# One accumulator of expert rows in place of two, with an ordering wait where the expert changes

### Which function is being tuned?

```python
# x: the residual stream after the mixer, h: its modulated layer norm
topk_logits, topk_idx = top_k(h @ gate_w.T + gate_b, 4)        # 32 experts
topk_weight = softmax(topk_logits)
xt = repeat(h, 4)[argsort(flat_idx)]                           # rows sorted by expert
gate = minimum(ragged_dot(xt, w_gate) + b_gate, 7.0)
up = clip(ragged_dot(xt, w_up) + b_up, -7.0, 7.0)
outs = ragged_dot((up + 1) * gate * sigmoid(1.702 * gate), w_down) + b_down
x = x + gb * sum over the 4 experts of (outs * topk_weight)    # gb per batch
```

### What does the change do?

There is one sum, `acc_d`. Every addition goes to it. An addition waits for the one two slots before it, as before, and, by a flag from a new table `tab_w`, also for the one directly before it if that belonged to another expert (rows of one expert name different tokens). The flags are made in the routing stage and packed by four, and GpSimd reads one word for each group of four slots. The last stage reads one sum, in eight half batches in place of eight whole ones, and no longer adds.

```diff
@@ mixer: the store of the residual stream
-                        sp.dma_start(acc_d[0][(c - 1) * P:c * P, :], x2g[:, :]).then_inc(s_sx, 16)
+                        sp.dma_start(acc_d[(c - 1) * P:c * P, :], x2g[:, :]).then_inc(s_sx, 16)
@@ -1223,7 +1223,7 @@
     mod_d = nc.dram_tensor("mod_d", [BATCH, 7 * HID], F32, kind="Internal").ap()
     cum_d = nc.dram_tensor("cum_d", [UNITS, HEADS, 3, UT], BF16, kind="Internal").ap()
     h2_d = nc.dram_tensor("h2_d", [(NT + 1) * P, TOK], F32, kind="Internal").ap()
-    acc_d = [nc.dram_tensor(f"acc_d{i}", [(NT + 1) * P, HID], F32, kind="Internal").ap() for i in range(2)]
+    acc_d = nc.dram_tensor("acc_d", [(NT + 1) * P, HID], F32, kind="Internal").ap()
 
     with ExitStack() as whole:
         def sb(name, shape, dt=F32, ctx=whole):
@@ -1258,6 +1258,7 @@
         tab_f = sb("tab_f", [1, EXP], I32)
         tab_u = sb("tab_u", [1, GROUPS], I32)
         tab_s = sb("tab_s", [1, 1], I32)
+        tab_w = sb("tab_w", [1, GROUPS], I32)
         wr = sb("wr", [P, RAW, WEXP])
         w_in = [sem(f"w_in{i}") for i in range(RAW)]
         zeroed = sem("zeroed")
@@ -1308,6 +1309,7 @@
             packed = tb("packed", [1, GROUPS])
             packed_i = tb("packed_i", [1, GROUPS], I32)
             old = tb("old", [1, GROUPS], I32)
+            fresh = tb("fresh", [1, COLS])
             ev = tb("ev", [P, TK])
             ws = tb("ws", [P, NT])
             r_const = sem("r_const")
@@ -1369,10 +1371,7 @@
                 @block.sync
                 def _(sp):
                     sp.wait_ge(r_zero, 1)
-                    sp.dma_start(acc_d[0][NT * P:, :], zero[:, 0:HID]).then_inc(zeroed, 16)
-                    sp.dma_start(acc_d[1].rearrange("(n p) d -> p n d", p=P),
-                                 zero[:, 0:HID].rearrange("p (o d) -> p o d", o=1)
-                                 .broadcast_to([P, NT + 1, HID])).then_inc(zeroed, 16)
+                    sp.dma_start(acc_d[NT * P:, :], zero[:, 0:HID]).then_inc(zeroed, 16)
                     sp.dma_start(h2_d[NT * P:, :], zero[:, :]).then_inc(zeroed, 16)
                     sp.wait_ge(r_sum, TOPK)
                     sp.dma_start(h2_d[0:NT * P, HID:TOK].rearrange("(t p) e -> p t e", p=P),
@@ -1380,7 +1379,7 @@
                     for n in range(EARLY):
                         load_weights(sp, n)
                     sp.wait_ge(r_tokw, 16)
-                    sp.wait_ge(zeroed, 48)
+                    sp.wait_ge(zeroed, 32)
 
                 @block.scalar
                 def _(act):
@@ -1500,6 +1499,15 @@
                                                             in1=of_group(eid, first + 1), op0=ALU.mult, op1=ALU.add))
                         link(nc.vector.scalar_tensor_tensor(out=tab[:, :], in0=packed[:, :], scalar=float(EXP),
                                                             in1=of_group(eid, first), op0=ALU.mult, op1=ALU.add))
+                    link(nc.vector.memset(fresh[:, 0:1], 0.0))
+                    link(nc.vector.tensor_tensor(fresh[:, 1:], bank[3][0:1, 1:COLS], eid[:, 0:COLS - 1], ALU.not_equal))
+                    link(nc.vector.scalar_tensor_tensor(out=packed[:, :], in0=of_group(fresh, 1), scalar=float(EXP),
+                                                        in1=of_group(fresh, 0), op0=ALU.mult, op1=ALU.add))
+                    link(nc.vector.scalar_tensor_tensor(out=packed[:, :], in0=packed[:, :], scalar=float(EXP),
+                                                        in1=of_group(fresh, -1), op0=ALU.mult, op1=ALU.add))
+                    link(nc.vector.scalar_tensor_tensor(out=packed[:, :], in0=packed[:, :], scalar=float(EXP),
+                                                        in1=of_group(fresh, -2), op0=ALU.mult, op1=ALU.add))
+                    link(nc.vector.tensor_scalar(tab_w[:, :], packed[:, :], 16.0, None, ALU.mult))
                     link(nc.vector.tensor_scalar(packed_i[:, :], packed_i[:, :], 6, None, ALU.logical_shift_left))
                     link(nc.vector.tensor_tensor(tab_p[:, :], packed_i[:, :], old[:, :], ALU.bitwise_or))
                     link(nc.vector.tensor_copy(tab_f[:, :], cin[0:1, :]))
@@ -1553,6 +1561,7 @@
             y_made = sem("y_made")
             y_read = sem("y_read")
             may_write = sem("may_write")
+            may_add = sem("may_add")
             passed = sem("passed")
             landed = sem("landed")
 
@@ -1614,24 +1623,31 @@
                     def gather(s):
                         pool.indirect_dma_start(xg[s % 4][:, :], None, h2_d, rows(s)).then_inc(gathered[s % 4], 16)
 
-                    def add_rows(s):
+                    def add_rows(s, fresh):
                         if s >= 2:
                             pool.wait_ge(scattered[s % 2], 16 * (s // 2))
                             pool.sem_inc(may_write, 1)
+                        if s >= 3:
+                            pool.wait_ge(scattered[(s - 1) % 2], fresh + 16 * ((s - 1) // 2))
+                        elif s >= 1:
+                            pool.wait_ge(scattered[(s - 1) % 2], 16 * ((s - 1) // 2 + 1))
+                        pool.sem_inc(may_add, 1)
                         pool.wait_ge(y_read, s + 1)
-                        pool.indirect_dma_start(acc_d[s % 2], rows(s), yo[s % 4][:, :], None,
+                        pool.indirect_dma_start(acc_d, rows(s), yo[s % 4][:, :], None,
                                                 compute_op=ALU.add).then_inc(scattered[s % 2], 16)
 
                     for s in range(4):
                         gather(s)
 
                     def turn(g):
-                        for i in range(UNROLL * g, UNROLL * (g + 1)):
+                        word = pool.value_load(tab_w[0:1, g:g + 1], min_val=0, max_val=2 ** 20 - 1)
+                        for u in range(UNROLL):
+                            i = UNROLL * g + u
                             pool.wait_ge(w_set, i + 1)
                             pool.wait_ge(x_turned, i + 1)
                             gather(i + 4)
                             if i >= LAG:
-                                add_rows(i - LAG)
+                                add_rows(i - LAG, (word >> (5 * u)) & 16)
 
                     groups(pool, turn)
                     most = pool.value_load(tab_s[0:1, 0:1], min_val=16, max_val=32 * GROUPS)
@@ -1762,44 +1778,39 @@
                 return sb(name, shape, dt, cb)
 
             ya = [kb(f"ya{b}", [P, NQ, HID]) for b in range(BATCH)]
-            yb = [kb(f"yb{b}", [P, NQ, HID]) for b in range(BATCH)]
-            c_y = [sem(f"c_y{b}") for b in range(BATCH)]
+            c_y = [sem(f"c_y{b}_{i}") for b in range(BATCH) for i in range(2)]
             c_out = sem("c_out")
-            c_sum = sem("c_sum")
             c_done = sem("c_done")
 
-            def rows(t, b):
-                return t[b * SEQ:(b + 1) * SEQ, :].rearrange("(q p) d -> p q d", p=P)
+            def rows(t, b, i):
+                r0 = b * SEQ + 2 * i * P
+                return t[r0:r0 + 2 * P, :].rearrange("(q p) d -> p q d", p=P)
+
+            def half(t, b, i):
+                return t[b][:, 2 * i:2 * i + 2, :]
 
             with nc.Block() as block:
                 @block.sync
                 def _(sp):
                     for b in range(BATCH):
-                        sp.dma_start(ya[b][:, :, :], rows(acc_d[0], b)).then_inc(c_y[b], 16)
+                        for i in range(2):
+                            sp.dma_start(half(ya, b, i), rows(acc_d, b, i)).then_inc(c_y[2 * b + i], 16)
                     sp.wait_ge(c_out, 16 * 2 * BATCH)
 
                 @block.scalar
                 def _(act):
-                    for b in range(BATCH):
-                        act.dma_start(yb[b][:, :, :], rows(acc_d[1], b)).then_inc(c_y[b], 16)
                     for b in range(BATCH):
                         for i in range(2):
                             act.wait_ge(c_done, 2 * b + i + 1)
                             act.dma_start(out[b, 2 * i * P:2 * (i + 1) * P, :].rearrange("(q p) d -> p q d", p=P),
-                                          ya[b][:, 2 * i:2 * i + 2, :]).then_inc(c_out, 16)
+                                          half(ya, b, i)).then_inc(c_out, 16)
 
                 @block.vector
                 def _(dve):
-                    def half(t, b, i):
-                        return t[b][:, 2 * i:2 * i + 2, :]
-
                     dve.wait_ge(c_gb, 16 * BATCH)
                     for b in range(BATCH):
-                        dve.wait_ge(c_y[b], 32)
                         for i in range(2):
-                            nc.vector.tensor_tensor(half(ya, b, i), half(ya, b, i), half(yb, b, i), ALU.add).then_inc(c_sum, 1)
-                        for i in range(2):
-                            dve.wait_ge(c_sum, 2 * b + i + 1)
+                            dve.wait_ge(c_y[2 * b + i], 16)
                             nc.vector.tensor_tensor(half(ya, b, i), half(ya, b, i),
```

### What did one profiled run look like?

One profiled execution on the slowest core, in us unless ns is written; L12 is line 12 of the kernel. 1 busy time (PEld: TensorE's weight loads), 2 busy tenths in 40 slices (PEclk: granted clock), 3 DMA queues, 4 the chain that ended last, 5 costly groups with the idle time before them and its releaser, 6 DMA issues. The chain is left out here.

```text
span 1366.3 us, 21082 instructions
## 1 busy us (share of the span) xinstructions
PE 1182.3 (87%) x6583; PEld 715.7 (52%) x6583; DVE 869.8 (64%) x1629; ACT 618.4 (45%) x1329; POOL 466.0 (34%) x424
## 2 busy tenths in 40 slices
PE   5869998989989899999897447999999999999960
PEld 3636665666656656666554234445444444444430
DVE  3768778698687986978866483444444444444435
ACT  1566766757668576685665122222222222222210
POOL 4120341333323323142243222444444444444430
PEclk8979999999999999999997657999999999999985
DMA  6623322342224322342210267968897998755549
GB/s 210 223 67 102 80 86 70 106 117 63 80 76 122 90 69 86 87 111 64 79 42 33 85 238 295 325 143 242 258 354 218 314 292 235 182 96 95 91 80 368
DMA packets 101380, 204.12 MB, mean 149 GB/s; under 512 B 17517, under 2 KB 56703, under 8 KB 96275
## 3 DMA queue, kind: packets, MB, share of 16 engines
q1 hardware_dynamic: 77240, 148.07, 32.3%
q0 software_dynamic: 18848, 46.02, 16.0%
q10 hardware_dynamic: 5179, 8.61, 1.7%
HBM read 162.50 MB, written 40.17 MB: 148 GB/s over the span
## 5 line engine op out<-in xcount | busy, mean ns | idle before, releaser
L1664 PE MATMUL bank<-wr,xT 128*128 x672 | 303.0, 594 | 0.2 <-issue 0.2
L526 PE MATMUL bank<-hT,wring 128*128 128x256 f32 x1152 | 279.4, 394 | 8.3 <-ACT cv L706 5.7
L526 PEld LDWEIGHTS bank<-hT,wring 128*128 128x128 f32 x1152 | 219.6, 197 | 47.6 <-issue 11.1
L1622 POOL DMA_INDIRECT acc_d<-yo,idx x82 | 130.2, 1588 | 242.1 <-DVE yo L1753 242.1
L1664 PEld LDWEIGHTS bank<-wr,xT 128*128 128x128 f32 x672 | 127.8, 191 | 160.3 <-issue 160.3
L1731 DVE TENSOR_TENSOR gu<-bank,br 128x512 f32<-128x512 f32 x84 | 58.1, 692 | 219.8 <-PE bank L1664 219.8
L759 ACT ACTIVATE M<-bank 128x512 f32<-128x512 f32 x256 | 139.1, 600 | 102.3 <-PE bank L486 102.2
L1713 ACT ACTIVATE at<-bank 128x256 f32<-128x256 f32 x83 | 31.9, 384 | 338.3 <-PE bank L1671 338.3
L1183 DVE TENSOR_TENSOR M<-M,cbm 128x1024 f32<-128x1024 f32 x128 | 167.3, 1307 | 26.0 <-ACT M L764 24.8
L1680 PE MATMUL bank<-wr,at 128*128 x328 | 154.3, 593 | 0.0
L764 ACT ACTIVATE M<-M 128x512 f32<-128x512 f32 x256 | 148.3, 640 | 0.0
(11 more groups left out here) (244 smaller groups left out, 1647.0 us busy)
## 6 DMA issues: line engine op xcount, KB each, us to landing
wr<-in_wexp SPq DMA_DIRECT2D x32, 1536.0 KB, 9.3
wring<-in_w_in SPq DMA_DIRECT2D x72, 512.0 KB, 4.3
br<-in_bexp SPq DMA_DIRECT2D x32, 512.0 KB, 11.0
acc_d<-zero SPq DMA_DIRECT2D x1, 4352.0 KB, 13.6
x_in<-in_x SPq DMA_DIRECT2D x8, 512.0 KB, 4.0
x<-in_x SPq DMA_DIRECT2D x16, 256.0 KB, 3.1
acc_d<-x2g SPq DMA_DIRECT2D x16, 256.0 KB, 4.6
h_d<-h SPq DMA_DIRECT2D x16, 256.0 KB, 2.7
```

Of the source, the lines that this page charges most:

```text
L526: last = nc.tensor.matmul(t[:, side * UT:(side + 1) * UT], w[:, k, side * P:(side + 1) * P], hT[:, k, :], start=(k == 0), stop=(k == KH - 1))
L1622: pool.indirect_dma_start(acc_d[s % 2], rows(s), yo[s % 4][:, :], None, compute_op=ALU.add).then_inc(scattered[s % 2], 16)
L1664: product = nc.tensor.matmul(GUB[c][:, :], xT[c][:, k * P:(k + 1) * P], part(wr, rings[u + LAG], k * 2 * FF, 2 * FF), start=(k == 0), stop ...
```

### How fast was the old version?

| | us |
|---|---|
| three timed executions | 1370.62, 1371.8, 1367.21 (median 1370.62) |
| profiled execution | 1368.04 |
| its span in the profile | 1366.3 |
| routing, about | 780 to 825 |
| expert stage, first to last TensorE work | 833 to 1321 |
| last addition's start to the first read of the last stage | 1322.6 to 1331.3 |
| last stage | 1331.3 to 1366.3 |

### What was predicted before the run?

The prediction took TensorE to bound the expert stage and DMA the last stage. Its terms summed as 1370.6 - 10 + 1.3 + 5 = 1367 us; it predicted 1366 us, range 1359 to 1376.

### Did it help?

New time over old: 1.0214, so slower.

The changed kernel takes 1400.59 us (median of 1394.05, 1399.36, 1401.81 and 1402.69), against 1370.82 us before: a ratio of 1.0214, with a 95% interval of 1.0175 to 1.0253. It is slower by 2.1%, some 30 us. Its profiled execution is the fastest of the four, with a span of 1392.3 us, 26.0 us over the span before.

A forecast was written before the change was run, and what follows sets the result against it.

The forecast's parts named there:

- The last stage's number: Last stage: the second sum's 4.19 MB is no longer read, leaving 8.39 MB; counted as 10 us saved.
- a later first write and a less full pipe: Last stage: reasons for counting 10 us saved, where an unchanged DMA rate would save 11.7 us.
- The routing: Routing: six small dependent VectorE operations, about 0.2 us each, run past TensorE's last index product and add 1.3 us.
- the removed zeroing would save nothing: Zeroing of the second sum: it ended long before the weights were wanted, so dropping it saves nothing.
- the third term: Expert stage: additions held at expert changes delay GpSimd's gathers and stall TensorE, 5 us in all.
- two or three such runs: Expert stage: runs of one-slot experts add up delays, 8.6 us after two, 12.9 after three, stalling TensorE 1 to 5 us each.
- The single change: Expert stage: one expert change delays the next addition 4.3 us beyond the step, but is absorbed as the load is over.
- The part after 1120 us: Expert stage after 1120 us: landings are shorter than a step, so nothing waits.
- The worst case named: Expert stage: delays pile up in every run of short experts, landings staying at 10 us; some 15 us of stalls, 1377 us.

### Why was the prediction wrong?

The prediction said 1366 us, with a range up to 1376 us, from three terms: 10 us saved in the last stage, 1.3 us more of routing and 5 us of stalls of TensorE. The kernel took 1400.59 us. The main cause is the new wait of an addition for the one directly before it, which holds up the gathers behind it in GpSimd's queue. With even and odd slots added to two sums again and every wait kept, the kernel took 1399.85 us; with the same two sums and the waits made empty it took 1359.99 us. That is 39.9 us for the waits alone.

The last stage's number was right, its reasons only in part. It went from 35.0 to 24.8 us, a saving of 10.3 us where 10 were forecast. DMA bound it before and after (12.58 MB at 356 GB/s, then 8.39 MB at 338 GB/s). At an unchanged rate it would have been 11.7 us; the prediction took 1.7 us off for a later first write and a less full pipe. The rate was lower, as it said, but the first write went out 5.2 us after the first read, where before it was 12.6 us. It came earlier, not later, so that the 1.7 us came out is in part luck.

The routing was right. The six added VectorE operations lengthened the part of the chain past TensorE's last index product from 0.23 to 1.52 us, and the time from the routing's first zeroing to the first gather from 46.59 to 47.91 us, 1.3 us as forecast. That the removed zeroing would save nothing is borne out too: the two kernels with two sums still zero the second one, and they take 47.90 us for the same stretch, with the same added operations.

The mechanism of the third term was right in the main. An addition that lands in about 10 us while weights are loaded holds the next one, GpSimd issues the gather behind it late, and TensorE waits for the rows. With gathers issued eight slots ahead in place of four, GpSimd's waits stayed (150.3 us, against 141.2 us in the change), but the time fell to 1366.57 us. With only an eighth of the weights and biases loaded from the ninth expert on, the additions landed in a median of 4.9 us, under the 5.8 us between two slots, and the time was 1359.91 us with all waits in place.

The step that failed is the size of that term: "two or three such runs to stall TensorE by 1 to 5 us each, 5 us in all". It measured 36.3 us, the growth of the stretch from the first gather to the last addition in the profiled execution, the fastest of the four; the runs with and without the waits put it at 39.9 us. Of the 36.3 us, 25.5 us are TensorE's waits for gathers and 10.4 us are added busy time. Four things were mis-sized in it.

- The number of stalls. TensorE waited for gathers 14 times, for 0.3 to 4.3 us, together 25.5 us. Between 990 and 1045 us, behind a run of experts of one and two slots, six of seven slots stalled it: 2.02, 1.93, 0.82, 1.80, 0.34 and 2.85 us. A step is no longer than a landing here, so GpSimd's queue was still behind when the next gather was due: the gathers of these six slots were issued 5.4 to 10.2 us before they were transposed, in place of 11.7 us.
- The single change. The prediction said that one change is absorbed, because by then the load is over. Some were (GpSimd held for 7.21 us until 961.41 us, no stall), but not all. An addition started at 1149.52 us with the queue caught up, the next one, of another expert, went out only at 1161.27 us, though its result was ready at 1155.45 us (the profile puts this wait down to VectorE, which had long been done), and the gather behind it at 1163.16 us. A load had been issued at 1160.96 us, the rows took 8.5 us, and TensorE stood for 2.57 us.
- The part after 1120 us. The prediction said that landings are shorter than a step there. In the kernel before, additions started between 1120 and 1220 us had a median landing of 5.4 us but a longest one of 9.1 us, as weights are loaded until 1160 us. Of the 25.5 us, 7.0 us fell after 1120 us.
- The clock, which had no term. The four longest stalls are each followed by slow matmuls: the granted clock was 0.57 in the 4 us after the stall of 4.33 us, and four matmuls took 3.35 us in place of 1.88 us. Over the stage the same 1510 TensorE instructions took 497.86 us in place of 487.45 us, 10.4 us more, and some 6.5 us of these are the lower clock.

One more cost was not in the description of the change. The second and the third addition wait for the one before them whatever the expert. The stall of 4.33 us, the longest, is behind these two waits.

The worst case named, 15 us of stalls and 1377 us, had the right form, delays that pile up in runs of short experts, and was less than half of the measured 36.3 us for the same reasons.

### What carries over to other kernels?

A wait in an in-order queue is paid by everything behind it: before an ordering wait is added, ask what else that queue has to issue, and whether it is issued far enough ahead to stand a whole landing's delay. Price such a wait with landings at their longest, not their median. Where a gather's lead is as short as the longest landing (here 11.7 against 11.9 us), expect such waits to stall the engine that wants the rows, and close runs of them to stall it again and again, until the trace shows otherwise. A stall of the bounding engine can cost more than its length when that engine's clock falls with idling: here 25.5 us of waiting came with some 6.5 us lost to the lower clock.

### What did the runs show of the hardware?

The granted clock did not fall with the start of a wait. It was still 1.00 from 876 to 882 us, where TensorE was idle for 4.33 us, and 0.57 from 882 to 886 us, when it worked again. In the wait of 2.85 us it had fallen by the time that work went on: the four transposes behind it took 1.12 us, against 0.65 us behind the wait of 4.33 us. After waits of up to 2.02 us it did not fall. So TensorE's waits alone understate a long stall, and the busy time has to be compared too.

With the same waits, additions to one tensor took no longer than additions to two tensors in turn: 1400.59 against 1399.85 us, with median landings of 6.3 and 6.7 us (840 to 1220 us). As the waits keep most additions apart, this doesn't show what additions to one tensor cost without them.
